# Four age classes of expert tiles, and the up product ahead of the next turn, in a convolution and mixture-of-experts kernel

**Profiler page.** How to read it: one execution, slowest core, us unless ns; L and a number is a source line. 1 busy time by engine, 2 the same in 40 slices (tenths; PEclk the granted TensorE clock), 3 DMA queues, 4 the chain that set the end, 5 groups by cost and what they waited for, 6 DMA issues and landing times.

```text
span 355.7 us, 7187 instructions
## 1 busy us (share of the span) xinstructions
PE 306.6 (86%) x2135; PEld 259.1 (73%) x2135; DVE 241.5 (68%) x644; ACT 220.3 (62%) x395; POOL 159.9 (45%) x176
## 2 busy tenths in 40 slices
PE   6899999799989899893053999999997999999991
PEld 4334797586779666551052999999997999999991
DVE  5667846657951147897971677887873787888771
ACT  2699929756965478643032687877872565665650
POOL 3150048460000004551116777777777777554542
PEclk9999999999999999998555999999998999999997
DMA  7780295000000391000051222222336347620010
GB/s 248 235 324 8 68 336 184 0 0 3 1 2 2 100 333 40 0 1 3 1 251 31 61 71 74 71 71 79 79 108 204 104 132 200 186 60 26 31 34 6
DMA packets 21086, 33.53 MB, mean 94 GB/s; under 512 B 5094, under 2 KB 14987, under 8 KB 20410
## 3 DMA queue, kind: packets, MB, share of 16 engines
q1 hardware_dynamic: 16282, 23.99, 21.5%
q0 software_dynamic: 4256, 9.08, 8.3%
q10 hardware_dynamic: 512, 0.00, 0.1%
HBM read 19.14 MB, written 14.99 MB: 96 GB/s over the span
## 4 chain that ended last, share of the span: by engine, by line
PE 69%; DVE 12%; DMA 4%; ACT 4%; issue 4%; SPq 4%; POOL 1%; POOLq 0%; DVEq 0%; ACTq 0%
PE bank L781 19%; PE bank L790 19%; DVE Z L1124 5%; PE bank L607 4%; PE bank L774 3%; DMA Z<-in_z 2%; PE bank L585 2%; PE bank L577 2%; PE bank L687 2%; PE bank L686 2%; PE bank L550 2%; PE bank L708 2%; PE bank L715 2%; PE bank L726 2%; PE bank L309 1%
## 5 line engine op out<-in xcount | busy, mean ns | idle before, releaser
L781 PE MATMUL bank<-xgT,p2T 128*128 128x128 f32 x608 | 83.4, 282 | 0.1
L790 PE MATMUL bank<-Z,p2T 128*128 x608 | 82.1, 278 | 0.9 <-ACT p2T L955 0.6
L955 ACT ACTIVATE p2T<-p2T 128x512 f32<-128x512 f32 x76 | 47.9, 630 | 52.1 <-DVE p2T L1326 52.1
L781 PEld LDWEIGHTS bank<-xgT,p2T 128*128 128x128 f32 x608 | 76.2, 197 | 0.4 <-issue 0.4
L790 PEld LDWEIGHTS bank<-Z,p2T 128*128 128x128 f32 x608 | 74.4, 193 | 1.8 <-issue 1.6
L1326 DVE TENSOR_TENSOR p2T<-bank,b1T 128x512 f32<-128x512 f32 x76 | 52.5, 691 | 11.5 <-PE bank L781 5.0
L961 ACT ACTIVATE p2T<-Z 128x512 f32 x76 | 46.6, 614 | 0.0
L246 POOL TENSOR_TENSOR XR<-XR,ZA 128x512 f32<-128x512 f32 x6 | 9.2, 1530 | 65.9 <-DVE ZA L241 65.9
L524 POOL DMA_INDIRECT out<-ZA x29 | 28.5, 981 | 21.8 <-DVE ZA L1341 19.0
L510 POOL DMA_INDIRECT ZA<-xrows,idx x31 | 29.8, 961 | 18.7 <-DVE idx L1312 9.5
L519 POOL DMA_INDIRECT brows<-ZA x31 | 31.0, 999 | 9.5 <-issue 8.2
(11 more groups left out here) (245 smaller groups left out, 531.2 us busy)
## 6 DMA issues: line engine op xcount, KB each, us to landing
brows<-blank SPq DMA_DIRECT2D x1, 5016.0 KB
Z<-in_z SPq DMA_DIRECT2D x4, 1024.0 KB, 8.8
ZA<-brows SPq DMA_DIRECT2D x29, 132.0 KB
xrows<-XR SPq DMA_DIRECT2D x1, 2176.0 KB, 6.6
Z<-in_w SPq DMA_DIRECT2D x1, 2048.0 KB, 9.3
ZB<-brows SPq DMA_DIRECT2D x9, 132.0 KB
b2s<-in_b SPq DMA_DIRECT2D x1, 512.0 KB, 8.8
ZA<-xrows,idx POOLq DMA_INDIRECT x31, 2.5
```

Source lines behind the costliest of these rows:

```text
L781: mm = pe.matmul(bank[2 + n % 2][:, k * P:(k + 1) * P], w1t[:, n % 2, k * P:(k + 1) * P], xgT[:, n % 2, :], start=True, stop=True)
L790: mm = pe.matmul(bank[6 + n % 2][:, 0:P], hg[:, n % 2, k * P:(k + 1) * P], w2s[:, bass.ds(e * F + k * P, P)], start=(k == 0), stop=(k == K ...
L955: act.activation(hg[:, n % 2, :], hs[:, n % 2, :], ACT.Gelu).then_inc(s["fge"], 1)
```

**Timings so far.**

| what | value |
|---|---|
| median of 3 runs (lowest, highest) | 358.35 us (357.86, 360.6) |
| the profiled execution's own time; its span | 357.51 us; 355.7 us |
| TensorE matmuls busy (share of the span) | 306.6 us (86%) |
| VectorE, ScalarE, GpSimd busy | 68%, 62%, 45% |
| up products (line 781), 608 matmuls | 83.4 us |
| down products (line 790), 608 matmuls | 82.1 us |
| scatter to `brows` (line 519), mean of one on GpSimd | 999 ns |

**Reference program.**

```python
t = _to_tokens(x)                      # 4096 rows of 128
t = t + _L0_ffn_ref(_ln_t(t), W_g, w1, b1, w2, b2)

def _L0_ffn_ref(x, W_g, w1, b1, w2, b2):
    logits = einsum('bsh,he->bse', x, W_g)
    probs = softmax(logits)
    top_w, top_idx = top_k(probs, 2)
    h = gelu(einsum('bsh,ehf->bsef', x, w1) + b1)
    expert_out = einsum('bsef,efh->bseh', h, w2) + b2
    sel = take_along_axis(expert_out, top_idx[..., None], axis=2)
    return einsum('bskh,bsk->bsh', sel, top_w)
```

**Modification.** Three bounds (40, 64 and 100 partitions) in place of one (64) part the second-half tiles of an expert into four classes, so the loads of tiles 0 to 3, 4 to 9, 10 to 18 and 19 to 37 of the second half wait for 16, 22, 31 and 38 scatters. The routing counts the rows of each expert under each bound, and its tiles, segments and steps are wider by that. On TensorE the up product of the next tile is issued before the turn of the one after it, not behind it.

```diff
-CUT = P // 2
-LO_OLD = (CUT * C + (E_ - 1) * (P - 1)) // P
-HI_OLD = -(-(CUT * C - (E_ - 1) * (P - 1)) // P)
+CUTS = (40, 64, 100)
+LEVELS = len(CUTS) + 1
+SPILL = (E_ - 1) * (P - 1)
+LO_OLD = [(cut * C + SPILL) // P for cut in CUTS] + [HALF]
+HI_OLD = [-(-(cut * C - SPILL) // P) for cut in CUTS] + [HALF]
...
-                    if t == HALF:
-                        for u in range(LO_OLD):
-                            scattered(sp, u)
-                    if t == HALF + HI_OLD:
-                        for u in range(LO_OLD, HALF):
-                            scattered(sp, u)
+                    needed = next(lo for lo, hi in zip(LO_OLD, HI_OLD) if t - HALF < hi)
+                    for u in range(landed, needed):
+                        scattered(sp, u)
+                    landed = needed
...
-            pool.wait_ge(s["segs"], 1)
-            pool.tensor_copy(leap[:, 0, :, 1:E_], b_n[:, :, 0:E_ - 1]).then_inc(s["from_segs"], 1)
-            pool.tensor_copy(leap[:, 0, :, E_ + 1:2 * E_], a_n[:, :, 1:E_]).then_inc(s["from_segs"], 1)
-            pool.wait_ge(s["segs"], 3)
-            pool.tensor_tensor(leap[:, 0, :, E_:E_ + 1], seg_to[:, :, E_:E_ + 1], seg_at[:, :, 3 * E_ - 1:3 * E_],
-                               ALU.subtract).then_inc(s["from_segs"], 1)
-            pool.tensor_scalar(started[:], seg_at[:, :, E_:3 * E_], iota_p[:, 0:1], None, ALU.is_le)\
+            pool.tensor_copy(shift[:, 0], up_to[:, :, 0:LEVELS * E_]).then_inc(s["from_segs"], 1)
+            pool.wait_ge(s["segs"], 4)
+            pool.wait_ge(s["from_segs"], 1)
+            pool.tensor_tensor(shift[:, 0], shift[:, 0], seg_at[:, :, E_:], ALU.subtract).then_inc(s["from_segs"], 1)
+            pool.tensor_scalar(started[:], seg_at[:, :, E_:], iota_p[:, 0:1], None, ALU.is_le)\
+                .then_inc(s["from_segs"], 1)
+            pool.wait_ge(s["from_segs"], 2)
+            pool.tensor_tensor(shift[:, 1].rearrange("p k (g e) -> p k g e", e=E_),
+                               shift[:, 0].rearrange("p k (g e) -> p k g e", e=E_),
+                               seg_at[:, :, 0:E_].unsqueeze(2).to_broadcast([P, TOP, LEVELS, E_]), ALU.add)\
                 .then_inc(s["from_segs"], 1)
             pool.wait_ge(s["from_segs"], 4)
-            pool.tensor_tensor(leapt[:], leap[:], started[:].unsqueeze(1).to_broadcast([P, 2, TOP, 2 * E_]), ALU.mult)\
+            pool.tensor_tensor(leap[:, 0, :, 1:], shift[:, 1, :, 1:], shift[:, 1, :, 0:LEVELS * E_ - 1], ALU.subtract)\
                 .then_inc(s["from_segs"], 1)
-            pool.wait_ge(s["segs"], 4)
+            pool.wait_ge(s["from_segs"], 5)
+            pool.tensor_tensor(leapt[:], leap[:], started[:].unsqueeze(1).to_broadcast([P, 2, TOP, LEVELS * E_]),
+                               ALU.mult).then_inc(s["from_segs"], 1)
...
-            pe.matmul(bank[7][:, TOP * E_:2 * TOP * E_], ones[:], cnt[:], start=True, stop=True)
-            pe.matmul(bank[7][:, 2 * TOP * E_:3 * TOP * E_], old_rows[:], cnt[:], start=True, stop=True)\
-                .then_inc(s["rank"], 1)
+            for n in range(LEVELS):
+                rows = ones[:] if n == LEVELS - 1 else old_rows[:, n, :]
+                mm = pe.matmul(bank[7][:, (n + 1) * TOP * E_:(n + 2) * TOP * E_], rows, cnt[:], start=True, stop=True)
+            mm.then_inc(s["rank"], 1)
...
-            tiles(pe, expert_of, (x_turn, 2), (up, 1), (down, 0))
+            tiles(pe, expert_of, (up, 1), (x_turn, 2), (down, 0))
...
-            step(dve.tensor_scalar(seg_n[:, :, 0:2 * E_].rearrange("p k (g e) -> p g k e", g=2), ntile[:], 7, None,
-                                   ALU.logical_shift_right))
-            dve.tensor_tensor(seg_n[:, :, 2 * E_:3 * E_], seg_n[:, :, 0:E_], seg_n[:, :, E_:2 * E_], ALU.subtract)\
+            dve.tensor_scalar(up_to[:, :, E_:].rearrange("p k (g e) -> p g k e", g=LEVELS), ntile[:], 7, None,
+                              ALU.logical_shift_right).then_inc(s["segs"], 1)
+            dve.tensor_scalar(seg_n[:, :, 0:E_], ntile[:, LEVELS - 1], 7, None, ALU.logical_shift_right)\
                 .then_inc(s["segs"], 1)
             dve.wait_ge(s["segs"], 1)
+            dve.tensor_tensor(seg_n[:, :, E_:], up_to[:, :, E_:], up_to[:, :, 0:LEVELS * E_], ALU.subtract)\
+                .then_inc(s["rt_"], 1)
```

More of the change, by code:

```diff
@@ L139, in build @@
         re_ = sb("re_", [P, 10, TOP, E_])
[L140 to L148, removed]
+        ntile = sb("ntile", [P, LEVELS, TOP, E_], I32)
+        up_to = sb("up_to", [P, TOP, (LEVELS + 1) * E_], I32)
+        seg_n = sb("seg_n", [P, TOP, (LEVELS + 1) * E_], I32)
+        seg_to = sb("seg_to", [P, TOP, (LEVELS + 1) * E_])
+        seg_at = sb("seg_at", [P, TOP, (LEVELS + 1) * E_])
+        restart = sb("restart", [P, TOP, (LEVELS + 1) * E_])
+        round_up = sb("round_up", [P, LEVELS, TOP])
+        started = sb("started", [P, TOP, LEVELS * E_])
+        shift = sb("shift", [P, 2, TOP, LEVELS * E_])
+        leap = sb("leap", [P, 2, TOP, LEVELS * E_])
+        leapt = sb("leapt", [P, 2, TOP, LEVELS * E_])
         at_step = sb("at_step", [P, 2, 2 * TOP])
@@ L151, in build @@
         on_diag = sb("on_diag", [P, 2 * TOP, HALF], BF16)
-        old_rows = sb("old_rows", [P, P], BF16)
+        old_rows = sb("old_rows", [P, len(CUTS), P], BF16)
         table = sb("table", [P, 2 * TOP * HALF], I32)
@@ L382, in _ @@
             tile_of = []
+            landed = 0
             for j in range(0, HALF, 2):
@@ L429, in _ @@
             pool.memset(leap[:, 0, :, 0:1], 0.0).then_inc(s["cst"], 1)
-            pool.memset(leap[:, 1, :, E_:E_ + 1], float(1 - E_)).then_inc(s["cst"], 1)
+            pool.memset(leap[:, 1, :, E_::E_], float(1 - E_)).then_inc(s["cst"], 1)
             pool.memset(blank[:], 0.0).then_inc(s["blank_set"], 1)
@@ L484, in _ @@
             pool.tensor_copy(XR[:, :, BIAS_], st[:, 4, :]).then_inc(s["side_set"], 1)
-            a_n, b_n = seg_n[:, :, E_:2 * E_], seg_n[:, :, 2 * E_:3 * E_]
             pool.wait_ge(s["cst"], 12)
             pool.wait_ge(s["segs"], 1)
-            pool.tensor_copy(leap[:, 0, :, 1:E_], b_n[:, :, 0:E_ - 1]).then_inc(s["from_segs"], 1)
-            pool.tensor_copy(leap[:, 0, :, E_ + 1:2 * E_], a_n[:, :, 1:E_]).then_inc(s["from_segs"], 1)
-            pool.wait_ge(s["segs"], 3)
-            pool.tensor_tensor(leap[:, 0, :, E_:E_ + 1], seg_to[:, :, E_:E_ + 1], seg_at[:, :, 3 * E_ - 1:3 * E_],
-                               ALU.subtract).then_inc(s["from_segs"], 1)
@@ L498, in _ @@
                 .then_inc(s["from_segs"], 1)
-            pool.wait_ge(s["segs"], 4)
+            pool.wait_ge(s["from_segs"], 5)
+            pool.tensor_tensor(leapt[:], leap[:], started[:].unsqueeze(1).to_broadcast([P, 2, TOP, LEVELS * E_]),
+                               ALU.mult).then_inc(s["from_segs"], 1)
+            pool.wait_ge(s["segs"], 5)
             pool.tensor_tensor(steps[:], at_step[:, 0, :], at_step[:, 1, :], ALU.add).then_inc(s["from_segs"], 1)
-            pool.wait_ge(s["from_segs"], 6)
+            pool.wait_ge(s["from_segs"], 7)
@@ L747, in _ @@
             pe.wait_ge(s["wk"], 1)
-            pe.wait_ge(s["mh_set"], 25)
+            pe.wait_ge(s["mh_set"], 25 + LEVELS)
             pe.matmul(bank[7][:, 0:TOP * E_], lower[:], cnt[:], start=True, stop=True)
-            pe.matmul(bank[7][:, TOP * E_:2 * TOP * E_], ones[:], cnt[:], start=True, stop=True)
-            pe.matmul(bank[7][:, 2 * TOP * E_:3 * TOP * E_], old_rows[:], cnt[:], start=True, stop=True)\
-                .then_inc(s["rank"], 1)
-            pe.wait_ge(s["from_segs"], 7)
+            for n in range(LEVELS):
+                rows = ones[:] if n == LEVELS - 1 else old_rows[:, n, :]
+                mm = pe.matmul(bank[7][:, (n + 1) * TOP * E_:(n + 2) * TOP * E_], rows, cnt[:], start=True, stop=True)
+            mm.then_inc(s["rank"], 1)
+            pe.wait_ge(s["from_segs"], 8)
             pe.matmul(bank[3][:, 0:2 * TOP * HALF], ones[:], on_diag[:].rearrange("p a t -> p (a t)"),
@@ L1008, in _ @@
             dve.memset(old_rows[:], 0.0).then_inc(s["mh_set"], 1)
[L1009 to L1013, removed]
+            dve.memset(up_to[:, :, 0:E_], 0).then_inc(s["mh_set"], 1)
+            dve.wait_ge(s["mh_set"], 23)
+            for k in (0, E_):
+                dve.memset(restart[:, :, k:k + 1], 0.0).then_inc(s["mh_set"], 1)
+            for n, cut in enumerate(CUTS):
+                dve.memset(old_rows[0:cut, n, :], 1.0).then_inc(s["mh_set"], 1)
+            dve.memset(round_up[:, 0:LEVELS - 1, 1:2], 0.0).then_inc(s["mh_set"], 1)
             def ln_rows():
@@ L1245, in _ @@
             dve.wait_ge(s["rank"], 1)
[L1246 to L1249, removed]
-            step(dve.tensor_scalar(seg_n[:, :, 0:2 * E_].rearrange("p k (g e) -> p g k e", g=2), ntile[:], 7, None,
-                                   ALU.logical_shift_right))
-            dve.tensor_tensor(seg_n[:, :, 2 * E_:3 * E_], seg_n[:, :, 0:E_], seg_n[:, :, E_:2 * E_], ALU.subtract)\
```

(18 more changed lines are left out.)

**After the run.** Run time stayed within half a per cent, down by 0.41%.

The changed kernel takes 356.71 us (median of 20 runs, 354.69 to 358.76) against 358.25 us before (20 runs): a ratio of 0.9959, 95% interval 0.9940 to 0.9978. It is faster by 1.5 us (0.4%), about half of what was forecast. The profiled execution has a span of 354.4 us, 1.3 us less.

A forecast was written before the change was run, and what follows sets the result against it. The prediction took TensorE to be the limit up to the end. Its terms: 358.35 - 4.8 (stop) + 0.6 (routing) + 1.0 (order) = 355.2 us, range 353.4 to 357.6.

The forecast's parts named there:

- The stop: At the second half's first turn on TensorE: the 3.20 us load wait and its aftermath go, saving 4.8 us.
- The routing: Before the tile loop: more and wider GpSimd steps, one more VectorE operation and two small products add 0.6 us.
- The order: In the tile loop: VectorE's copy waits for a later turn, losing 0 to 0.03 us a tile, 1.0 us over 76.
- The rival with the other end: In the tile loop: later GELU holds every down product 0.06 us, 4.6 us in all, ending at 358.9; no chance given.

**Why the prediction was wrong in its size.**

**The main cause.** The change does two things, and the second takes back most of what the first brings. With the four classes alone the kernel took 352.46 us, 5.5 us less than before. With TensorE's new order alone, and the old single bound, it took 357.84 us against 357.97, no difference. Both together took 356.71 us, 1.5 us less than before: beside the classes the new order costs about 4 us (3.2 to 3.6 us of it are found in the traces, below), where the prediction gave it 1.0.

**The stop: right.** The prediction put the wait at the first turn of the second half, with the slow products behind it, at 4.8 us and expected all of it to come through. The stretch around the half fell from 12.79 to 7.80 us, by 5.0 us. The prediction's step of 1.89 us is that of one pair of turns; with the first half's mean of 1.93 its estimate would be 4.7 us, no real difference. The loads started 7.2 us sooner where some 6 us were expected, since a scatter came every 1.29 us and not every 1.0: the table's mean of 999 ns leaves out 0.30 us between two. It came through to the end: what followed the last tile took 7.14 us before and 7.16 us after.

**The routing: right in size, by luck.** Forecast 0.6 us; the chain from the scan of the counts to the last index grew from 16.04 to 16.45 us, 0.4 us. But the forecast counted on VectorE waiting for wider and additional GpSimd steps (it took them for two more; there is one). VectorE did not wait: GpSimd's result lay ready 0.7 us before VectorE read it in the changed kernel, and 1.7 us in the kernel before. What grew was VectorE's own part, by an operation and wider ones. The kernel reached that scan 0.2 us earlier in the profiled execution, so the first gather started 0.2 us later.

**The order: this is the step that failed.** The prediction saw the mechanism: VectorE's copy of the turned tile stands ahead of the bias and now waits for a turn issued behind the up product, so GELU and the down product come later. It sized the loss at 0 to 0.03 us a tile and took 1.0 us in the sum, since it set GELU's delay of some 0.25 us against 0.15 us that it read as room between GELU's end and the down product's weight load, and 0.11 us for the turn now ahead of that load. The 0.15 us were no room: they are the least time from the end of a GELU to the weight load that waits for it, the same in all six traces, and 59 of the 76 down products already came at it before the change. The bias came 0.20 us later; with 0.11 us of room that leaves about the 0.1 us by which TensorE then stood. In the trace the two halves grew by 1.25 us over 35 tiles and 0.92 us over 36, 0.036 and 0.026 us a tile, 2.2 us in all. On top came 1.3 us while the pipeline filled, for which the sum had no term; about 1.0 us of that is the order's, as shown below. So the order took 3.2 us instead of 1.0, or 3.6 where the two halves are set against those of the classes alone (1.34 and 1.21 us longer). With the stop and the routing each 0.2 us better than forecast, and 0.2 us from before the scan, that is -5.0 + 0.4 + 2.2 + 1.3 - 0.2 = -1.3 us in the profiled executions, where the sum had -3.2; the medians fell by 1.5 us.

Why the loop lost: the bias has no slack either. Before, it started 0.15 us behind the end of the up product; after, 0.35 us behind it, since the copy waited 0.21 us for the turn and held the bias. GELU then ended too late, in the stretch looked at in every second tile, and TensorE stood about 0.1 us. That this is the cause, and not the turn's place or the row loads' traffic, is shown by turning each tile one earlier, and normalising it one earlier, with the new sequence of up product, turn and down product kept: 447 matmuls in 50 us in both halves against 435 and 438 in the changed kernel, and 352.57 us.

The fill: the new order issues the first up product ahead of the second turn, at TensorE's lower clock (granted clock 0.50 from 192 to 198 us, which is 1.2 GHz), so the second turn comes late and the second up product waits 0.38 us for a copy that used to be done by then. The changed kernel's trace from its first turn on, and behind it the first up and the first down product of the kernel before:

```profile
192.37 0.48 PE L784 MATMUL bank<-ident,ZA 128*128 128x128 f32 x1 [5.13 <-ACT ZA L978]
...
194.21 2.05 PE L791 MATMUL bank<-xgT,p2T 128*128 128x128 f32 x8 [1.37 <-ACT p2T L971]
...
196.05 0.42 PE L784 MATMUL bank<-ident,ZA 128*128 128x128 f32 x1
...
196.85 2.08 PE L791 MATMUL bank<-xgT,p2T 128*128 128x128 f32 x8 [0.38 <-DVE xgT L1337]
...
198.94 1.39 PE L800 MATMUL bank<-Z,p2T 128*128 x8
```
```profile
193.96 2.05 PE L781 MATMUL bank<-xgT,p2T 128*128 128x128 f32 x8
...
197.67 1.15 PE L790 MATMUL bank<-Z,p2T 128*128 x8
```

From the first gather to the first down product's add it took 11.48 and 11.67 us in the two kernels with the new order, and 10.17 to 10.91 us in the four with the second turn ahead of the first up product. Of this, the stretch from the first up product to the first down product differs cleanly with the order: 4.73 and 4.72 us with the new one, 3.71 in the kernel before and 3.76 with the classes alone, so the order costs 1.0 us there (with the turn three tiles ahead it was 4.2 us in both kernels, a third turn and its wait included). The rest lies in the first down product itself, which took 1.15 us before, 1.39 in the changed kernel, 1.62 with the order alone and 1.80 with the classes alone, and does not follow the order; the clock rose at different times, too (the granted clock from 196 to 198 us was 0.66 before and 0.50 in those three), but what part that has was not tested.

**The rival with the other end.** It had the later GELU hold the down product by 0.06 us a tile, 4.6 us, and an end at 358.9 us (its own terms add up to 358.75). The mechanism was the real one, at about half that size a tile.

**What no part of the prediction saw.** It took the stop as something that only the classes could remove. GpSimd's scatters go at their own pace, so the loads start at a time that the products do not set: with the order alone they started at 268.29, 1.0 us later than before, while the products reached the half 3.1 us later. The wait there was 0.24 us instead of 3.20. Slowing the products hides the stop; it does not pay for it.

**What to carry to other kernels.**

When an engine's order is changed, look at the in-order queues of the engines that serve it: a copy that now waits for a later producer holds everything behind it, and the page shows this as idle time that moves from one line to the one ahead of it (11.3 to 25.8 us on the copy, 11.5 to 0.5 us on the bias). Before a gap between two engines' instructions is counted as slack, look for the smallest such gap in the whole trace: one that is never undercut (0.14 to 0.15 us here) is the hand-over and not room. Time the parts of a combined change apart: here one part alone was worth 5.5 us and both together 1.5 us. And a stage that is run further ahead needs all its suppliers further ahead; the earlier turn alone made the first half slower, 399 matmuls in 50 us, until the normalising moved with it.

**What the runs showed of the hardware.**

One wait of 3.20 us at TensorE cost about 5.0 us. Behind it the eight matmuls of an up product took 1.91 us where they took 1.06 us at full clock. The granted clock in the kernel before was 0.50 from 270 to 272 us and 0.59 from 270 to 273; in the changed kernel, without the stop, it was 1.00 there. The Trainium skill, in TensorE: Matmul & The Clock Gate, section What's actually happening, says that the clock has two levels, 1.2 and 2.4 GHz, and that the lower one is the default which activity lifts; the 0.50 behind the stop, and the 1.00 from 273 us on, agree.

GpSimd's indirect scatters kept a pace of their own wherever GpSimd was behind the products: one in 1.29 us (0.98 us and 0.30 us between them) in the kernel before, one in 1.29 to 1.42 us in the changed one.

A weight load on TensorE that waited for GELU on ScalarE began no less than 0.14 us behind GELU's end, in all six traces; most began 0.14 to 0.15 us behind it in the kernel before and in the changed one (59 and 69 of 76).
